# Position columns in two 32-row groups per head, 64-row tiles in the third score unit, value rows of 65 columns

### What is the reference?

```python
q = rmsnorm((x @ Wq).reshape(B, T, H, D)); k = rmsnorm((x @ Wk).reshape(B, T, H, D))
v = (x @ Wv).reshape(B, T, H, D)
gate = softplus(einsum('bthd,hd->bht', k, u_n) / sqrt(D))
bias = -max(i - j, 0) * omega_eff[h] * gate[b, h, j]          # causal: -inf where j > i
scores = einsum('bihd,bjhd->bhij', q, k) * scale + bias
y = einsum('bhij,bjhd->bihd', softmax(scores), v)
out = y.reshape(B, T, H * D) @ Wproj
```

### Which lines change?

The gate columns of a token tile are kept 160 columns apart instead of 64, and head b's columns stand 64 apart instead of 32. One transpose of 128 columns per key block replaces two of 64 columns. It is taken so that head b's 32 rows land at partition 64b for even key blocks and at 64b + 32 for odd ones, with zeros in the other group. The first and second unit (key blocks 0 and 1) go on reading one 32-row group each. The third unit (key blocks 3 and 2) reads all 64 rows of head b. The value rows carry one column of ones in place of two: `pv` moves 65 columns instead of 66.

```diff
--- before.py
+++ after.py
@@ -129,7 +129,7 @@
     HG = H // 2
     PAIRS = H // 2
     AL = 8
-    VW = D + 2
+    VW = D + 1
     G = 4
     EG = E // G
     assert (B, P, T, C, H, D, NB) == (2, 128, BANK, 128, 16, 64, 9)
@@ -203,7 +203,9 @@
         q_tok = qk[:, 0:NT * HD].rearrange("p (n h d) -> p n h d", h=H, d=D)
         k_tok = qk[:, NT * HD:2 * NT * HD].rearrange("p (n h d) -> p n h d", h=H, d=D)
         vg = [sb(f"v{g}", [P, NT, HG * VW]) for g in range(2)]
-        al = sb("alibi_tok", [P, NT, 2 * AL * PAIRS // 2], BF16)
+        GROUP = AL * PAIRS // 2
+        AL_STEP = P + GROUP
+        al = sb("alibi_tok", [P, NT * AL_STEP - GROUP], BF16)
         al_rest = sb("alibi_rest", [P, 2, NT, HG])
         alT = [sb(f"alibi_keys{g}", [P, T], BF16) for g in range(2)]
         alQ = sb("alibi_queries", [P, PAIRS // 2, T], BF16)
@@ -554,7 +556,7 @@
             for g in range(2):
                 pool.memset(vg[g][:, :, 0:HG * VW].rearrange("p n (h d) -> p n h d", d=VW)[:, :, :, D:VW], 1.0)
             pool.memset(wtok[:, :, :], 0.0)
-            pool.memset(al[:, :, :], 0.0).then_inc(pads_ready, 1)
+            pool.memset(al[:, :], 0.0).then_inc(pads_ready, 1)
 
             def ln_rsqrt(name, t, off):
 
@@ -961,10 +963,8 @@
                                       start=c == 0 and lhs is kh and rhs is ql, stop=False)
                     c += n
 
-            def positions(t, m, k, copy, j, b):
-
-                group = AL * PAIRS // 2
-                rows_ = slice((2 * copy + b) * group, (2 * copy + b + 1) * group)
+            def positions(t, m, k, j, b, rows_):
+
                 end = sum(max(WIDTH[i], MIN_COLS) for i in UNITS[k][:UNITS[k].index(j) + 1])
                 return pe.matmul(ps_s[(3 * m + k) % 2][b][:, end - WIDTH[j]:end], alT[m // 4][rows_, j * P:(j + 1) * P],
                                  alQ[rows_, m % 4, T - WIDTH[j]:T], start=False, stop=j == UNITS[k][-1])
@@ -981,14 +981,15 @@
                     pe.wait_ge(al_rows_ready, m + 1)
                 for k in range(2):
                     for b in range(2):
-                        positions(t, m, k, k, UNITS[k][0], b).then_inc(scores_ready, 1)
+                        at = b * D + k * GROUP
+                        positions(t, m, k, UNITS[k][0], b, slice(at, at + GROUP)).then_inc(scores_ready, 1)
 
             def third_unit(t, m):
 
                 products(t, m, 2)
                 for j in UNITS[2]:
                     for b in range(2):
-                        last = positions(t, m, 2, 0, j, b)
+                        last = positions(t, m, 2, j, b, half_of(b))
                         if j == UNITS[2][-1]:
                             last.then_inc(scores_ready, 1)
 
@@ -1048,8 +1049,8 @@
                         pe.wait_ge(ident_ready, 1)
                         pe.wait_ge(pads_ready, 1)
                     for n in range(NT):
-                        last = pe.transpose(w.bitcast(BF16)[0:P // 2, n * P:(n + 1) * P], al[:, n, :], ident_b[:, :])
-                        last = pe.transpose(w.bitcast(BF16)[P // 2:P, n * P:(n + 1) * P], al[:, n, :], ident_b[:, :])
+                        at = n * AL_STEP - n % 2 * GROUP
+                        last = pe.transpose(w.bitcast(BF16)[:, n * P:(n + 1) * P], al[:, at:at + P], ident_b[:, :])
                     last.then_inc(al_turned, 1)
                 elif kind == "xT":
                     if t >= 0:
@@ -1467,8 +1468,8 @@
 
                 def column(k, r):
 
-                    heads = al[:, :, :].rearrange("p n (b z) -> p n b z", b=2)
-                    return heads.rearrange("p n b (m r) -> p n m b r", r=AL)[:, :, :, :, 3 * k + r]
+                    return bass.AP(al[:, :].tensor, al[:, :].offset + 3 * k + r,
+                                   [list(al[:, :].ap[0]), [AL_STEP, NT], [AL, PAIRS // 2], [D, 2]])
 
                 def pairs(a):
 
@@ -1893,7 +1894,7 @@
     for b in range(2):
         for m in range(nt):
             for r in range(3):
-                for at in (32 * b, 64 + 32 * b):
+                for at in (64 * b, 64 * b + 32):
                     coef[at + 8 * m + r, 0, m] = 1.0
                     coef[at + 8 * m + 3 + r, 1, m] = 1.0
     sel = np.zeros((96, NB - 1, P), np.float32)
```

### What does the profiler show before the change?

One profiled execution on the slowest core, in us unless ns is written; L12 is line 12 of the kernel. 1 busy time (PEld: TensorE's weight loads), 2 busy tenths in 40 slices (PEclk: granted clock), 3 DMA queues, 4 the chain that ended last, 5 costly groups with the idle time before them and its releaser, 6 DMA issues.

```text
span 243.3 us, 6708 instructions; the slowest of 8 cores (241.6 to 243.3 us)
## 1 busy us (share of the span) xinstructions
PE 224.9 (92%) x2691; PEld 186.9 (77%) x2691; DVE 175.8 (72%) x492; ACT 144.2 (59%) x312; POOL 59.0 (24%) x114
## 2 busy tenths in 40 slices
PE   0598899999999999899999999999999999999992
PEld 0387578878778788687898788877868888998892
DVE  2676868949876758877717894788597668579864
ACT  2496698886878879659817768746445131423220
POOL 2450392330221320203302322403032012100062
PEclk9997999999999999999999999999999999999999
DMA  5799001000000000000000000000000000000002
GB/s 130 205 302 274 7 1 46 3 0 3 4 0 3 4 1 3 0 5 0 3 0 3 1 3 3 4 0 3 3 0 3 4 0 0 3 0 0 4 5 82
DMA packets 5230, 6.76 MB, mean 28 GB/s; under 512 B 880, under 2 KB 3312, under 8 KB 5200
## 3 DMA queue, kind: packets, MB, share of 16 engines
q1 hardware_dynamic: 4992, 6.32, 9.2%
q10 hardware_dynamic: 208, 0.02, 0.1%
HBM read 5.82 MB, written 0.52 MB: 26 GB/s over the span
## 4 chain that ended last, share of the span: by engine, by line
PE 66%; DVE 16%; ACT 8%; issue 4%; POOL 3%; DMA 2%; POOLq 0%; ACTq 0%; DVEq 0%
PE ps_work L1012 15%; PE ps_scores L960 13%; PE ps_work L937 6%; PE ps_work L944 5%; PE ps_work L939 5%; PE ps_work L938 5%; PE ps_work L1153 3%; PE ps_work L1094 3%; PE ps_scores L969 3%; ACT probs L701 2%; PE ps_work L1020 2%; PE ps_scores L1162 2%; DMA xin<-in_x 2%; ACT sq L763 1%; DVE ssq L1428 1%
## 5 line engine op out<-in xcount | busy, mean ns | idle before, releaser
L589 POOL TENSOR_SCALAR_AFFINE_SELECT probs<-probs 128x384 f32<-128x384 f32 x64 | 31.8, 529 | 102.7 <-ACT probs L701 102.7
L701 ACT ACTIVATE probs<-ps_scores 128x384 f32<-128x384 f32 (+1 forms) x96 | 43.7, 535 | 21.2 <-PE ps_scores L969 21.1
L1012 PEld LDWEIGHTS ps_work<-v,probs 128*64 128x64 f32 x1280 | 38.7, 138 | 4.1 <-issue 3.0
L1012 PE MATMUL ps_work<-v,probs 128*64 128x66 f32 x1280 | 40.9, 223 | 0.6 <-DVE th L1606 0.5
L1428 DVE TENSOR_REDUCE ssq<-sq 128x8 f32<-128x512 f32 x32 | 21.5, 681 | 9.4 <-ACT sq L763 9.1
L960 PE MATMUL ps_scores<-q_lo,k_hi 64*128 64x256 f32 (+2 forms) x128 | 24.2, 372 | 0.2 <-ACT probs L701 0.2
L1441 DVE TENSOR_TENSOR qk<-qk,rms 128x512 f32<-128x512 f32 x32 | 23.5, 772 | 0.1
L937 PE MATMUL ps_work<-w_lo,xT_hi 128*128 128x512 f32 x48 | 22.1, 460 | 0.9 <-ACT xT_hi L796 0.9
L763 ACT ACTIVATE sq<-ps_work 128x512 f32<-128x512 f32 x32 | 19.9, 621 | 3.3 <-PE ps_work L939 1.9
L960 PE MATMUL ps_scores<-q_hi,k_hi 64*128 64x256 f32 (+2 forms) x128 | 20.9, 320 | 0.0
L960 PE MATMUL ps_scores<-q_hi,k_lo 64*128 64x256 f32 (+2 forms) x128 | 20.9, 321 | 0.0
(11 more groups left out here) (216 smaller groups left out, 460.4 us busy)
## 6 DMA issues: line engine op xcount, KB each, us to landing
hT<-in_gate_up_T SPq DMA_DIRECT2D x3, 256.0 KB, 7.2
dn<-in_down_T SPq DMA_DIRECT2D x1, 576.0 KB, 9.2
xin<-in_x SPq DMA_DIRECT2D x2, 256.0 KB, 3.3
hT<-in_Wk SPq DMA_DIRECT2D x2, 256.0 KB, 5.7
hT<-in_Wq SPq DMA_DIRECT2D x2, 256.0 KB, 6.0
hT<-in_Wv SPq DMA_DIRECT2D x2, 256.0 KB, 6.1
probs<-in_WkT SPq DMA_DIRECT2D x1, 512.0 KB, 5.9
wp<-in_Wproj SPq DMA_DIRECT2D x1, 512.0 KB, 9.3
```

Of the source, the lines that this page charges most:

```text
L589: last = pool.affine_select(out=v, in_=v, compare_op=ALU.is_ge, fill=0.0, base=0, pattern=[[0, len(cols)], [1, P]], channel_multiplier=-1)
L701: act.activation(pr[2 * (m % 2) + b][:, c0:c0 + n], ps_s[(3 * m + k) % 2][b][:, skipped:skipped + n], ACT.Exp).then_inc(exp_ready, 1)
L1012: last = pe.matmul(y[rows_, i * P:i * P + VW], pr[h % 4][:, at:at + P // 2], vg[g][:, j, c:c + VW], start=(j == 0), stop=(j == i))
```

### What were the times without the change?

| | |
|---|---|
| median of 3 runs | 245.31 us (244.81 to 246.0) |
| the profiled execution | 245.05 us, span of its slowest core 243.3 us |
| TensorE matmul busy | 224.9 us, 92% of the span, 2691 instructions |
| TensorE weight load busy | 186.9 us, 77% |
| VectorE, ScalarE, GpSimd busy | 175.8, 144.2, 59.0 us |
| chain that ended last, by engine | PE 66%, DVE 16%, ACT 8%, issue 4%, POOL 3% |
| its largest lines | L1012 (`pv`) 15%, L960 (score products) 13%, L969 (`positions`) 3% |
| mean granted TensorE clock | 0.984 to 1.000 of full speed over the cores |

### Did it help?

Run time stayed within half a per cent, down by 0.47%.

| | before | after |
|---|---|---|
| median of 10 runs | 245.16 us (244.70 to 246.08) | 244.01 us (243.43 to 244.66) |
| ratio | | 0.9953, 95% interval 0.9936 to 0.9969 |
| profiled execution, span of its slowest core | 245.05 us, 243.3 us | 243.43 us, 241.7 us |
| TensorE matmul busy | 224.9 us, 2691 instructions | 222.5 us, 2675 |
| VectorE busy | 175.8 us | 178.3 us |

The kernel is 1.15 us faster, 0.47%, inside the range forecast and 0.2 us above the forecast time. The chance of 0.50 had been put on more than 0.5%.

The account below looks back on a forecast made before the run. TensorE's own instruction stream was taken as the bound between first scores and last attention output; 1.6 + 0.6 + 0.2 us sum to 2.4 us, of which 1.5 us was kept, giving 243.8 us, range 242.5 to 245.6 us.

Parts of the forecast that it names:

- The chance of 0.50: Whole kernel: 0.50 for faster by over 0.5%, 0.39 for within 0.5%, 0.11 for slower by over 0.5%.
- The bound: First scores to last attention output: TensorE's own stream is the bound; time saved there comes off, less later waits.
- The third unit: 16 x 0.1 = 1.6 us: Last product to first position matmul: 64-row position tiles remove the extra 0.11 us a pair, 1.6 us over 16 pairs.
- The rival: Same gap: it may come from the change of operand type and stay; only about 0.7 us left, 244.6 us.
- The value rows: Attention times value, 2.53 us a pair: one column in 66 less saves at most 0.04 us a pair, 0.6 us.
- The way to a slower kernel: Value rows in `pv`: if 65 columns cost as much as 68, 1.2 us more; with gap unchanged, 246.5 us.
- The turns of the gate columns: Four turns: four transposes instead of eight, no tile switch ahead of them, counted as 0.2 us in all.
- What is given back: Where TensorE waits for VectorE or ScalarE: some of the 2.4 us is lost again, 1.5 us kept.

### Why was the prediction nearly right, and which step failed?

The main cause of the 1.15 us is the height of the position tiles in the third unit. Before, 32-row position matmuls followed 64-row products, and the step from the last product to the first of them was 0.22 us; with 64-row tiles it is 0.12 us. With the third unit alone put back on 32-row tiles the step was 0.21 us again and the kernel took 244.99 us against 244.01 us; 0.59 of the 0.86 us that it had gained between the first scores and the last attention output were gone.

- **The bound.** It was said that TensorE's own stream sets the end there, so that time between two of its starts comes off, less what waits take back. That held in part. Some 1.7 us were saved locally between the first scores and the last attention output, and 0.86 us arrived (163.68 to 162.82 us, medians over the cores).
- **The third unit: 16 x 0.1 = 1.6 us, from the change of tile height.** Right in mechanism and about right in size: 0.09 us a pair, 1.44 us. The rival, that the gap comes from the change of operand type, fell: the type still changes from fp32r to bf16 there, and the gap is gone. In the first two units, which keep 32-row tiles, it is still there (0.28 us from a product of 384 columns instead of 0.18), and it went when they too were given 64-row tiles. The Trainium skill, TensorEngine Tiling (Array Packing), Tiling Modes, Key Properties, says that a change of tiling mode drains TensorE. The trace agrees in that the step with the change is 0.10 us longer than the one without; a drain as such is not seen in it.
- **The value rows: at most 0.6 us, one column in 66.** This is the step that failed; it measured nothing. The 80 matmuls of a pair take 2.53 us with 66 columns and 2.53 us with 65, and with 65 columns alone the kernel took 0.9992 of before (0.9978 to 1.0006). With only 34 columns they still took 2.50 us. The term took the moved columns for the pace, while the matmuls stood on a floor of about 31.6 ns each that hardly depends on them. Narrowing 6 of 20 weight loads from 64 to 48 columns gave 2.51 us, not the 2.34 us that a pace set by the loads would give, and only at 96 moving columns did the width show, with 3.50 us. What the floor is made of stays open. The way to a slower kernel, that an odd width is read worse, found no support in the same runs.
- **The turns of the gate columns (the transposes that put them on partitions): 0.2 us, four instead of eight, without a change of tile shape ahead of them.** Right in size: 0.17 us at the turn that stands before projections and 0.03 us at one that stands before scores, by the timeline. The place was another: the step into the turn before projections was 0.26 us and is 0.27 us, and the gain lies behind the first transpose, 0.35 us before and 0.21 us after up to the first projection, where the transposes now have the projections' 128*128 shape. That half as many transposes alone do little is seen at the turns before scores (0.03 us). With the third unit put back, the time from the first scores to the last attention output was 0.27 us less than before; the whole time of that kernel can't show it (0.9975 to 1.0002 of before).
- **What is given back: 0.9 us.** Measured against the local 1.7 us it was 0.8 us. The size was right, but it had been set without naming a place, and it met a sum that was 0.6 us too high for the value rows. The forecast of 243.8 us came out 0.2 us low, and that is in part luck: about 0.3 us of the measured 1.15 us is not found between first scores and last attention output. It may lie in the start of the first product, which scatters by 0.85 us between profiles, or in the noise, as the interval of the ratio (0.8 to 1.6 us) is wide enough for it.

Where it was given back: from the first score product to the second of the four turns of the gate columns (34.45 us before, 34.46 us after), four third units saved 0.36 us and nothing arrived. 0.09 us went into a longer wait of TensorE for GpSimd's masks at the first attention times value, which starts 8.35 us behind the first score product before and 8.34 us after. Another 0.09 us were saved at a place where the chain of waits runs on ScalarE and VectorE alone until the turn, so they only lengthened TensorE's wait there. The other 0.18 us reached VectorE's chain for the gate columns, which began 32.05 us behind the first score product instead of 32.23 us, and were lost in it. The earlier arrival made GpSimd's masks start together with VectorE's first casts (both at 59.85 us) instead of 0.09 us behind them (60.70 and 60.79 us), and the first three steps of the chain took 1.82 us instead of 1.64 us. With the third unit put back, in the same layout of the columns, the masks start 0.08 us behind the casts (61.02 and 60.94 us), the casts take 0.33 us again and the three steps 1.64 us, so the layout is not what slowed them. In the profiles of the other kernels it is the same: 1.82 us where masks and casts start together (all units on 64-row tiles), 1.64 us where the masks start 0.09 us later (65 columns alone). The Trainium skill, SBUF — State Buffer, SBUF: two separate sides, describes a pair of ports that GpSimd and some of VectorE's operations share and that one of them holds for a whole instruction; the trace agrees in that VectorE's small operations double, from 0.33 to 0.71 us a pair, while the masks run, but no run here separated the port from another cause.

From the second to the third turn all 0.36 us arrived. From the third to the fourth it was 0.23 of 0.36 us; a new wait of TensorE for the normalised outputs, 0.15 us, stands there. From the fourth turn to the last attention output 0.28 us arrived of four third units and the turn (0.36 + 0.17). There a wait for the expert products of VectorE grew from 0.49 to 0.57 us, and a stretch of expert projections, from one third unit to the next score product, took 5.74 us instead of 5.59 us with no wait in TensorE's rows; its cause stays open.

### What carries over to other kernels?

Look at the step between two starts on TensorE wherever the tile shape changes: here the step from 64-row to 32-row tiles cost 0.1 us each time, and padding a short contraction with zero rows to the height of its neighbours took it away. That pays only where the padded matmuls don't give up running side by side: with 64-row tiles in all three units each pair lost 0.07 us. Before trimming moving columns, find out whether they set the pace at all; a run with half of them shows it at once.

### What did the runs show of the hardware that was not expected?

- fp32 matmuls on two column tiles of 64 in turn cost 31 to 32 ns each at 34, 65 and 66 moving columns, and about the same with part of the loads at 48 columns instead of 64. The Trainium skill, TensorE: Matmul & The Clock Gate, Back-to-back issue gap, has an issue floor of about 25 ns up to 64 columns; the runs here agree that there is a floor, but measured it at 31 to 32 ns for fp32 with a weight load for every matmul, still in force at 66 columns. What makes the floor was not settled.
- A step of 0.32 us instead of 0.24 us also follows fp32 transposes when fp32r projections of the same 128-row tile begin, while the step from fp32r products to bf16 position matmuls of equal height costs nothing extra. Why the one pays and the other doesn't stays open; no run was made on it.
